# A graph layer's last edge pass with each turn's finished node tile updated inside it

### What does this kernel compute?

```python
msg_in = jnp.concatenate([x[row], edge_attr], axis=-1)
h = msg_in @ W1 + b1
h = jax.nn.gelu(_layernorm(h, g1, be1), approximate=False)
msg = h @ W2 + b2
agg = jax.ops.segment_sum(msg, col, num_segments=x.shape[0])
u = jnp.concatenate([x, agg], axis=-1) @ Wu + bu
u = jax.nn.gelu(_layernorm(u, gu, beu), approximate=False)
return u + x        # then x = _layernorm(x + that)
```

### What does the change do?

`update_stage` is gone. In turn k of the last edge pass, tile k - 3 of the nodes is updated: ScalarE copies its sums and features to fixed tiles, TensorE makes its products after the sums of the turn's first half, and VectorE's and ScalarE's steps for one tile are spread over three turns, in pieces between the steps of the edges. The last four tiles are updated together after the last group. VectorE adds the first half of a group's rows ahead of `add_sums` and the one-hot; TensorE makes the first half of the next group's products between the two halves of a group's sums. The sums of a group use one PSUM bank in place of two, since a bank is needed for the nodes. The degrees go through a DRAM tensor and are loaded per tile. If the edges' windows reach back too far for a tile to be finished three turns on, a further round is made (`late`); the pass is otherwise walked once.

```diff
+    LAGT = 3
...
+                    link(nc.vector.tensor_reduce(late[:], needf[:], AX.X, ALU.max))
+                    nc.vector.tensor_scalar(late[:], late[:], 0.0, None, ALU.is_gt)
...
+                    nc.vector.tensor_tensor(out=turnsi[:], in0=turnsi[:], in1=latei[:], op=ALU.add)
...
-        def sum_pass1(rows, ebuf, eaT, s, hid, hot, prod, var, std, rstd):
-            QB, TB, AB, BETA = range(4), 4, (5, 6), 7
+        def sum_pass1(rows, ebuf, eaT, s, hid, hot, prod, var, std, rstd, one, end):
+            QB, TB, AB, NODE, CONST = range(4), 4, 5, 6, 7
+            BE1, BEU = slice(0, H1), slice(H1, H1 + C)
+            NI = NG // 2
+            sumT, x1t, degt, w, u2, y, st, ag, sd, rs, sh, deg3 = one
+            w3, u23, y3, st4, ag4, ve4, rs4, sh4 = end
+            LASTS = range(NI - 1 - LAGT, NT)
+            nodes = banks[NODE][:, 0:C]
...
+                    def store(t):
+                        sp.wait_ge(s_y, t + 1)
+                        sp.dma_start(out[bass.ds(t * P, P), :], y[:]).then_inc(s_out, 16)
+                    def load_degrees(t):
+                        need(sp, s_A, t)
+                        sp.dma_start(degt[:], degs[:, bass.ds(t * P, P)]).then_inc(s_deg, 16)
+                    sp.dma_start(deg3[:], degs[:, LASTS[0] * P:NP]).then_inc(e_deg, 16)
...
-                def products(pe, k, u):
+                def products(pe, k, u, half):
                     g = 2 * k + u
                     pe.wait_ge(s_eaTsb, g + 1)
-                    for j in range(G):
+                    for j in range(half * G // 2, (half + 1) * G // 2):
                         if j % 2 == 0:
                             need(pe, s_s, G // 2 * g + j // 2 - 1)
                         h, q = divmod(j, P // EC)
                         nc.tensor.matmul(banks[QB[j % len(QB)]][:, 0:RW], eaT[u][q * EC:(q + 1) * EC, h, :],
                                          WQ[q * EC:(q + 1) * EC, :], start=True, stop=True).then_inc(s_q, 1)
-                def sum_group(pe, k, u):
+                def sum_group(pe, k, u, h):
                     g = 2 * k + u
-                    pe.wait_ge(s_act, 2 * g + 2)
-                    pe.wait_ge(s_hot, g + 1)
-                    need(pe, s_add[u], k)
+                    if h == 0:
+                        pe.wait_ge(s_act, 2 * g + 2)
+                        pe.wait_ge(s_hot, g + 1)
+                        need(pe, s_add[1 - u], k + u)
+                    for j in range(G):
+                        last = nc.tensor.matmul(banks[AB][:, h * WIN:(h + 1) * WIN],
+                                                hid[u][:, j, h * P:(h + 1) * P], hot[u][:, j, :],
+                                                start=j == 0, stop=j == G - 1)
+                    if h == HH - 1:
+                        last.then_inc(s_sum[u], 1)
+                def node_products(to, deg, x, sum_of):
+                    nc.tensor.matmul(to, deg, b2Wu[:], start=True, stop=False)
+                    nc.tensor.matmul(to, x, Wua[:], start=False, stop=False)
                     for h in range(HH):
-                        for j in range(G):
-                            last = nc.tensor.matmul(banks[AB[u]][:, h * WIN:(h + 1) * WIN],
-                                                    hid[u][:, j, h * P:(h + 1) * P], hot[u][:, j, :],
-                                                    start=j == 0, stop=j == G - 1)
-                    last.then_inc(s_sum[u], 1)
+                        last = nc.tensor.matmul(to, sum_of(h), W2Wu[:, h, :], start=False, stop=h == HH - 1)
+                    return last
+                def update_products(pe, t):
+                    pe.wait_ge(s_cp, t + 1)
+                    pe.wait_ge(s_deg, 16 * t + 16)
+                    need(pe, s_w1, t)
+                    node_products(nodes, degt[:], x1t[:], lambda h: sumT[:, h, :]).then_inc(s_A, 1)
+                def pe_turn(pe, k):
+                    first = isinstance(k, int)
+                    for u in range(2):
+                        more = not (first and k == NI - 1 and u == 1)
+                        products(pe, k, u, 1)
+                        if more:
+                            turn_edges(pe, k + u, 1 - u)
+                        if not (first and k < 1):
+                            sum_group(pe, k - 1, u, 0)
+                        if more:
+                            products(pe, k + u, 1 - u, 0)
+                        if not (first and k < 1):
+                            sum_group(pe, k - 1, u, 1)
+                        if u == 0 and not (first and (k < LAGT or k == NI - 1)):
+                            update_products(pe, k - LAGT)
                 @block.tensor
                 def _(pe):
                     turn_edges(pe, 0, 0)
-                    for k, u in ((0, 0), (0, 1)):
-                        products(pe, k, u)
-                        turn_edges(pe, k + u, 1 - u)
-                    @from_one(pe, NG // 2 - 1)
+                    products(pe, 0, 0, 0)
+                    @each(pe, NI - 1, LAGT)
                     def _(k):
-                        for u in range(2):
-                            products(pe, k, u)
-                            turn_edges(pe, k + u, 1 - u)
-                            sum_group(pe, k - 1, u)
-                    k = NG // 2 - 1
-                    products(pe, k, 0)
-                    turn_edges(pe, k, 1)
-                    sum_group(pe, k - 1, 0)
-                    products(pe, k, 1)
-                    sum_group(pe, k - 1, 1)
-                    sum_group(pe, k, 0)
-                    sum_group(pe, k, 1)
+                        pe_turn(pe, k)
+                    pe_turn(pe, NI - 1)
+                    for u in range(2):
+                        for h in range(HH):
+                            sum_group(pe, NI - 1, u, h)
+                    pe.wait_ge(s_add[1], NI)
+                    pe.wait_ge(s_w1, NI - LAGT - 1)
+                    pe.wait_ge(e_deg, 16)
+                    for k, t in enumerate(LASTS):
+                        at = slice(t * P, (t + 1) * P)
+                        last = node_products(banks[NODE][:, k * C:(k + 1) * C], deg3[:, k * P:(k + 1) * P], x1T[:, t, :],
+                                             lambda h: sums[:, h, at])
+                    last.then_inc(e_A, 1)
...
+                def copy_tile(act, t):
+                    act.wait_ge(s_add[1], t + 2)
+                    need(act, s_A, t)
+                    nc.scalar.copy(sumT[:], sums[:, :, bass.ds(t * P, P)])
+                    nc.scalar.copy(x1t[:], x1T[:, bass.ds(t, 1), :].rearrange("p t c -> p (t c)")).then_inc(s_cp, 1)
+                def node_deviation(act, t):
+                    act.wait_ge(s_ag, t + 1)
+                    n = 1 if isinstance(t, int) and t == 0 else 2
+                    nc.scalar.activation(sd[:, 0:n], ag[:, 0:n, 1], ACT.Sqrt, bias=epsb[:]).then_inc(s_sd, 1)
+                def normalized(act, t):
+                    act.wait_ge(s_sh, t + 1)
+                    need(act, s_out, 16 * t)
+                    nc.scalar.activation(y[:], u2[:], ACT.Identity, bias=sh[:], scale=rs[:, 1:2]).then_inc(s_y, 1)
+                def node_gelu(act, t):
+                    act.wait_ge(s_w, t + 1)
+                    nc.scalar.activation(w[:], w[:], ACT.Gelu).then_inc(s_gl, 1)
+                def act_turn(act, k):
+                    first = isinstance(k, int)
+                    t = k - LAGT
+                    begins = not first or 0 <= t < LASTS[0]
+                    has = lambda n: not first or t >= n
+                    for u in range(2):
+                        if u == 1 and has(2):
+                            normalized(act, t - 2)
+                        if not (first and k == NI - 1 and u == 1):
+                            keep_turned(act, k + u, 1 - u)
+                        if u == 0 and begins:
+                            copy_tile(act, t)
+                        if not (first and k + u < 1):
+                            gelu(act, k - 1 + u, 1 - u)
+                        if u == 0 and has(1):
+                            node_gelu(act, t - 1)
+                        deviation(act, k, u)
+                        if u == 1 and begins:
+                            node_deviation(act, t)
...
-                def variances(v, k, u, scale):
+                def variances(v, k, u, scale, piece):
                     g = 2 * k + u
                     v.wait_ge(s_s, G // 2 * (g + 1))
@@ -1396,16 +1526,20 @@
                                             in1=ebuf[u][:, :].rearrange("p (j c) -> p j c", c=EC),
                                             op=ALU.mult).then_inc(s_c, 1)
                     scale(range(0, 2))
+                    piece(0)
                     v.wait_ge(s_c, 3 * g + 1)
                     nc.vector.tensor_reduce(var[u][:], prod[:], AX.X, ALU.add).then_inc(s_c, 1)
                     scale(range(2, 4))
+                    piece(1)
```

(212 more changed lines are left out.)

126 lines of the change are left out of this document (removed).

### Where does the old version spend its time?

How to read it: one execution, slowest core, us unless ns; L and a number is a source line. 1 busy time by engine, 2 the same in 40 slices (tenths; PEclk the granted TensorE clock), 3 DMA queues, 4 the chain that set the end, 5 groups by cost and what they waited for, 6 DMA issues and landing times. The chain is left out here.

```text
span 2060.1 us, 49873 instructions
## 1 busy us (share of the span) xinstructions
PE 1578.8 (77%) x14090; PEld 1195.2 (58%) x14090; DVE 1687.5 (82%) x6236; ACT 1236.2 (60%) x1890; POOL 1423.1 (69%) x1413
## 2 busy tenths in 40 slices
PE   6888888869888886756777777777777777777796
PEld 5565556656565564534556656556566556566574
DVE  6898989939899996648888888888888888888546
ACT  2788989929899896334555545545555555555313
POOL 2577777727777776557777777777777777777235
PEclk7899999959999998667888888888888888888868
DMA  4100111110011110234444444444444444444101
GB/s 115 17 14 13 15 16 14 14 20 14 13 15 15 16 14 12 70 113 132 128 125 128 128 125 131 130 124 131 124 130 128 125 130 130 125 131 131 38 16 48
DMA packets 122036, 157.44 MB, mean 76 GB/s; under 512 B 59084, under 2 KB 95137, under 8 KB 121859
## 3 DMA queue, kind: packets, MB, share of 16 engines
q0 software_dynamic: 53504, 124.22, 23.6%
q1 hardware_dynamic: 67276, 30.72, 5.7%
q10 hardware_dynamic: 1078, 0.33, 0.1%
HBM read 143.09 MB, written 12.06 MB: 75 GB/s over the span
## 5 line engine op out<-in xcount | busy, mean ns | idle before, releaser
L676 POOL DMA_INDIRECT rows<-tab_x,idx x784 | 755.7, 964 | 267.2 <-issue 234.1
L894 ACT CAST counts<-banks 128x600 bf16<-128x600 f32 x1080 | 629.2, 705 | 77.4 <-PE banks L863 73.7
L863 PE MATMUL banks<-comp_hot,lo_hot 128*128 128x300 bf16 x2160 | 461.9, 299 | 78.2 <-DVE comp_hot L903 61.2
L1279 PE MATMUL banks<-WQ,eaT 32*128 32x289 f32 x1568 | 236.4, 507 | 280.1 <-DVE s L1369 278.7
L903 DVE TENSOR_SCALAR comp_hot<-wide,comp 128x600 bf16<-128x600 f16 x1080 | 398.0, 368 | 0.4 <-issue 0.4
L676 POOL DMA_INDIRECT rows<-tab_p,idx x248 | 279.1, 1125 | 126.7 <-issue 75.3
L1369 DVE TENSOR_TENSOR s<-rows,banks 128x578 f32<-128x578 f32 x392 | 279.9, 752 | 71.5 <-DMA rows<-tab_x,idx 41.5
L1383 DVE SCALAR_TENSOR_TENSOR hid<-s,rstd,bank 128x256 f32<-128x256 f32 x784 | 337.4, 472 | 0.0
L676 POOL DMA_INDIRECT rows<-tab_h,idx x248 | 279.7, 1128 | 80.8 <-issue 75.0
L1279 PEld LDWEIGHTS banks<-WQ,eaT 32*128 32x128 f32 x1568 | 101.2, 202 | 370.2 <-DVE s L1369 356.1
L1335 ACT ACTIVATE hid<-hid 128x1024 f32<-128x1024 f32 x196 | 207.2, 1057 | 174.2 <-DVE hid L1383 174.2
(11 more groups left out here) (252 smaller groups left out, 1576.3 us busy)
## 6 DMA issues: line engine op xcount, KB each, us to landing
ebuf<-in_edge_attr SPq DMA_DIRECT2D x98, 128.0 KB
rows<-tab_x,idx POOLq DMA_INDIRECT x784
tab_x<-n_tab SPq DMA_DIRECT2D x12, 578.0 KB, 3.8
rows<-tab_p,idx POOLq DMA_INDIRECT x248, 2.5
rows<-tab_h,idx POOLq DMA_INDIRECT x248, 2.7
out<-n_y SPq DMA_DIRECT2D x12, 256.0 KB, 2.3
idx<-in_src SPq DMA_DIRECT2D x160, 4.0 KB, 1.6
tab_p<-table SPq DMA_DIRECT2D x3, 256.0 KB, 3.2
```

What stands on the lines that cost most here:

```text
L676: nc.gpsimd.indirect_dma_start(out=rows[u][:, j, :], out_offset=None, in_=table[:, :], in_offset=bass.IndirectOffsetOnAxis(ap=idx[u][:, j: ...
L863: last = nc.tensor.matmul(Z[slot][:, b * 512:b * 512 + HB], lo_hot[oh][:], comp_hot[oh][:, b * HB:(b + 1) * HB], start=True, stop=True)
L894: nc.scalar.copy(to.rearrange("p (b a) w -> p b a w", b=2), of.rearrange("p b (a w) -> p b a w", w=W)).then_inc(f_act, 1)
L1279: nc.tensor.matmul(banks[QB[j % len(QB)]][:, 0:RW], eaT[u][q * EC:(q + 1) * EC, h, :], WQ[q * EC:(q + 1) * EC, :], start=True, stop=True). ...
```

### How long did it take before?

| | us |
|---|---|
| median of 3 runs (2055.12 to 2065.61) | 2058.69 |
| profiled execution, its own time | 2061.85 |
| span of its profile | 2060.1 |
| busy in the span: PE / DVE / ACT / POOL | 1578.8 / 1687.5 / 1236.2 / 1423.1 |

### Did it help?

The kernel now needs 4.8% less time.

The changed kernel takes 1960.8 us (median of 4 runs, 1954.6 to 1965.8) against 2056.9 us, 96 us less; the ratio over the runs of both is 0.9523, 95% interval 0.949 to 0.9556. Its profiled execution took 1965.8 us, with a span of 1964.2 us.

A forecast was written before the change was run, and what follows sets the result against it. The prediction took GpSimd's gathers to bound the pass, with VectorE next and the update stage behind it. It summed 2058.7 - 85 + 5 = 1979 us and predicted 1978 us, with a range from 1953 to 2008.

The forecast's parts named there:

- the sum of the prediction: Whole kernel: 2058.7 us less 85 for the update stage plus 5 in the pass, 1979 us.
- the gathers set the pace: Last edge pass: gathers and issue pauses fill 785.5 of 800 us; a group takes 10.29 us, GpSimd alone 10.10.
- The update stage's share: Behind the pass: 114.7 us go, 7.6 of products and 22 of following chain stay, so 85 us leave the path.
- VectorE's share: In the pass: nine small operations add 2 us per turn, 1 us per group; 9.9 busy, inside the gathers' 10.1.
- PE, for which I counted under 2 us per turn: In the pass: PE, busy 38.01 of 50 us, has room for a tile's products in each 20.6 us turn.
- the new order makes the room: VectorE in the pass: adding rows while PE sums removes its wait for the sums, 30.3 us in 39 groups.
- the order gives nothing: In the pass: no gain from the order, about 0.05 us per group lost with two engines almost full, 5 us.
- The way to the other side: In the pass: pieces stall VectorE on ScalarE and PE handoffs, 1.4 us per group, 137 us, time 2111; slower 0.03.

### Why was the prediction right?

The prediction was 1978 us, and 1960.8 were measured. The main cause: the update of the nodes used to stand behind the last edge pass, where the gathers rest, and now runs inside a pass whose length is set by GpSimd's gathers, 1.26 us each (0.956 busy and a pause of 0.30), eight for each group of 1,024 edges. From the last addition into the sums to the end of the span, 118.35 us became 28.8. With the update moved and the old order of VectorE and PE kept, the kernel took 0.9555 of the time of the kernel before, and its gathers' stretch was 1009.6 us against 1008.0; with the new order alone it took 0.997. The product of the two, 0.9526, agrees with the whole change's 0.9523.

By the sum of the prediction 80 us leave the kernel; the spans differ by 95.9. Of these 16 us, 4.5 lie in the share of the update stage and 13 in the pass, which was put at 5 us longer and came out 8 shorter; 2 us behind the last gather go the other way.

**That the gathers set the pace was right.** With one of eight gathers made a plain load of other rows on the sync queue, the changed kernel took 1903.9 us, some 56 us less, and the kernel before 2027.3 us, 27 less. That plain load holds the sync queue for 0.35 us. The Trainium skill, "DMA: Bandwidth & Descriptors", section "SWDGE vs HWDGE vs iDMA", says that GpSimd runs code to compute the descriptors of the transfers it issues, while those of the sync queue are made in hardware. The trace agrees: GpSimd has seven records per group in place of eight, at a mean of 957 ns against 956, and none for the plain load.

**The update stage's share was right to 5 us.** I took 114.7 us off for the stage and put back 7.6 us of products for the last four tiles and 22 us of norm, Gelu, norm and store, 85 us net. By the two stretches behind the last addition, 89.5 us went. The products took 5.2 us (1935.45 to 1940.63) and not 7.6, since the pace that I took for them was in part that of a low clock, and held four further matrix products per batch (0.86 us a batch at the full clock) that the change leaves out. The stage's first half before, its second half, and the products of the four tiles in the changed kernel (the last columns are the granted clock, the DMA share and GB/s):

```profile
1945.00:1990.00 45.00, 44.58 (x147) 31.95 (x148) 8.90 (x49) 2.90 (x6) 6.79 (x6) 0.50 0.02 7
...
1995.00:2038.00 43.00, 43.00 (x261) 32.25 (x262) 30.62 (x161) 15.94 (x35) 24.54 (x22) 1.00 0.15 44
```

```profile
1935.00:1941.00 6.00, 5.18 (x32) 4.15 (x32) 0.93 (x4) 0.00 (x0) 0.00 (x0) 1.00 0.01 3
```

So a part of what the stage cost was its clock. PE had been busy for 0.19 us of the 4 ahead of it, from 1941 to 1945. The first four batches took 43.8 us at a granted clock of 0.50, the lower of its two levels, later ones 6.0 us each at 1.00, the upper: by an estimate from these, 20 of the 89.5 us would have gone with a full clock alone. From the end of the products to the end of the span it is 23.6 us, but only 11 of these are the chain up to the last normalization at 1951.6, and the remaining 12.6 are the last store and the end of the pass's round. Before, 4.2 us followed the last normalization, and the round ended ahead of the update stage, in the 3.7 us between the last addition and the stage's start, which I had left out. The chain itself, from the products' end to the last normalization, shrank from 17.8 to 11 us, so that the tail came out near 22 us is luck.

**VectorE's share was mis-sized.** I counted nine operations that take 2 us together per turn, 1 us per group, which would have filled VectorE to 9.9 of the gathers' 10.1 us. The records of the nine do add up to 2.06 us per tile. But the busy time grew by less. From 1100 to 1800 us, in this order: the kernel before, with the new order alone, with the update alone, and the changed kernel:

```profile
1100.00:1800.00 700.00, 515.91 (x3394) 420.71 (x3392) 607.89 (x1765) 364.01 (x408) 522.62 (x543) 0.83 0.47 128
1100.00:1800.00 700.00, 537.21 (x3405) 417.84 (x3403) 598.22 (x1775) 365.82 (x410) 522.80 (x547) 0.83 0.47 129
1100.00:1800.00 700.00, 551.74 (x3641) 449.04 (x3640) 644.64 (x2064) 405.21 (x576) 524.12 (x542) 0.83 0.48 131
1100.00:1800.00 700.00, 581.29 (x3699) 454.89 (x3698) 646.63 (x2084) 406.28 (x579) 522.52 (x548) 0.83 0.48 132
```

The third busy time is VectorE's. With the groups of each at 10.30, 10.23, 10.32 and 10.22 us, by the first and last start of their gathers, it is 8.95, 8.74, 9.50 and 9.44 us per group. So the update added 0.55 us per group with the old order and 0.7 with the new one, and not 1; the new order by itself took 0.2 off. Records of successive VectorE instructions overlap by some 0.08 us (a scaling that began at 1502.07 us and took 0.34 was followed by the next start at 1502.33), so a short operation between others adds less than its own length. By an estimate from these numbers, nine times 0.08 off 2.06 us leaves 1.34 us per turn, 0.67 per group, which is near the measured. PE, for which I counted under 2 us per turn, went from 515.9 to 581.3 busy us of 700, 1.9 us per turn, of which 0.6 come with the order alone, and the pass did not wait for it.

**That the new order makes the room was wrong.** I had VectorE's wait for PE's sums go by the new order, and the update take its place; the row that I read has 30.3 us of that wait, for every second group, and with the others it is 55.9. The room was there without it: with the update moved and the old order put back the kernel took 1968.5 us, VectorE's wait for the sums fell from 55.9 to 19.9 us of 800, since the pieces of the update filled it, and the pass grew by 1.6 us.

**That the order gives nothing was wrong, too, in a small way.** I expected the pass to grow by 5 us, a figure with no row behind it; it became 8.0 us shorter. The order alone shortened it by 6.8 us, and the kernel to 0.997 of its time (0.9942 to 0.9998). The gathers' own records became shorter, 755.7 to 749.3 us for 784 of them, and GpSimd's idle time hardly moved, 267.2 to 265.9 us. From 1100 to 1800 us one trace each of the four kernels with all their gathers has a mean of 964 and 970 ns with the old order and 957 and 956 with the new, without and with the update in the pass. The gathers' lines with the new order alone and with the update alone:

```profile
L676 POOL DMA_INDIRECT rows<-tab_x,idx x547 | 523.7, 957 | 177.5 <-issue 169.3 <-DMA idx<-in_src 8.2
L695 POOL DMA_INDIRECT rows<-tab_x,idx x542 | 525.6, 970 | 176.2 <-issue 162.2 <-DVE s L1496 10.0 <-DMA idx<-in_src 4.0
```

It is a few long gathers that differ: 79 and 86 of 784 take over 1,000 ns with the old order, 30 and 25 with the new. What in the order does it was not tried.

**The way to the other side did not happen.** I named stalls of VectorE in handoffs with ScalarE and PE, 1.4 us per group. In the changed kernel VectorE's waits from 1100 to 1900 us are for gathered rows, 52.8 us of 800; it waits neither for the sums nor, in the pieces, for ScalarE.

### What carries over to other kernels?

When one engine's queue sets the length of a pass, look for stages outside of it that leave that queue idle: work moved from there into the pass costs nearly nothing until the second engine is full; here 0.55 to 0.7 us of VectorE time per group fitted. To see whether a queue sets the pace, take a little off it: an eighth of the gathers made the changed kernel 56 us faster and the kernel before 27. How much work will fit is not read from that alone: in the kernel before the next limit lay 0.3 to 0.4 us per group under the gathers, and yet more than that fitted, since VectorE did part of it in time that it had spent waiting. Freeing time on an engine that does not set the pace, as the new order alone did, mostly changes what it waits for: it was worth 0.3% here.

### What did the hardware show that I had not expected?

Clearing semaphores one at a time is seen at the end of a kernel. VectorE's queue, view of one line, before and after (count, duration in ns, first and last start):

```profile
L662 DVEq EVENT_SEMAPHORE_RANGE_CLEAR  x21: 54/54/54, 1942.4 to 1944.1; - x21
```

```profile
L681 DVEq EVENT_SEMAPHORE_RANGE_CLEAR  x45: 54/54/54, 1959.2 to 1962.9; - x45
```

One takes 54 ns and they follow each other at about 85, so the 24 more of the changed kernel cost 2 us by an estimate from these lines, at a place where no engine computes.

A fuller VectorE hardly slowed the gathers. With VectorE busy for 646.6 us of 700 against 598.2, both in the new order, their mean was 956 ns against 957; in the old order, at 644.6 against 607.9, it was 970 against 964, in one trace each. The Trainium skill, "SBUF — State Buffer", section "SBUF: two separate sides", warns that VectorE's two-port modes lock GpSimd out of writing descriptors. No run here shows whether such a lock lies behind the 6 ns.
